# Four graph layers on one core: when kept pieces of the adjacency matrix are loaded, and one inversion chain in place of two

### Which function is being tuned?

```python
def message(X, H):                        # first layer
    msg = H.T @ X
    inv_deg = 1.0 / H.sum(axis=0)
    inv_deg = where(isinf(inv_deg), 0.0, inv_deg)
    return msg * inv_deg[:, None]
...
h = maximum(layernorm(x), 0);  x = x + message(h, adj)
h = maximum(layernorm(x), 0);  x = x + conv1(h, adj, weight)     # relu(D (adj+I) D h W)
h = maximum(layernorm(x), 0);  x = x + conv2(h, adj, W, b)       # relu(D (adj+I) D (h W.T + b))
h = maximum(layernorm(x), 0);  x = x + rounds(h, v, adj, adj, ...)   # v = mlp(adj @ u); u = mlp(adj @ v); three times
```

### Which lines change?

Two things are changed. First, the times at which kept pieces are loaded: the two of the first superchunk are loaded in pass 0's second superchunk instead of its first, and the six others at every sixteenth piece of pass 1, from index 13 (the fourteenth piece) on, instead of at every ninth from index 4 (the fifth) on. The first of these six loads waits for the end of pass 0, and the queue issues in order. Second, VectorE's inversion of the column sums runs as one chain for both halves of a superchunk: two reciprocals, and then one instruction for each of three steps, instead of four instructions for each half. `add_message`, which reads the result, waits on the one semaphore.

```diff
-        inv_step = sems("inv_step", 2)
+        inv_step = sem("inv_step")
...
-                    if s == 0 and k in KEPT:
+                    if s == 1 and k in KEPT:
                         load_kept(KEPT.index(k))
...
                 for k in range(KT):
-                    if p == 1 and (s * KT + k) % 9 == 4 and len(KEPT) + (s * KT + k) // 9 < SC * len(KEPT):
+                    if p == 1 and (s * KT + k) % 16 == 13 and len(KEPT) + (s * KT + k) // 16 < SC * len(KEPT):
                         eng.wait_ge(pieces_used, FIRST)
-                        load_kept(len(KEPT) + (s * KT + k) // 9)
+                        load_kept(len(KEPT) + (s * KT + k) // 16)
...
             def invert_col_sums(h, G, s):
 
+                if h == 1:
+                    return
                 eng.wait_ge(pieces_used, (G + 1) * PER)
-                if h == 0 and s > 0:
+                if s > 0:
                     eng.wait_ge(split_summed, s)
-                eng.reciprocal(inv_raw[:, h, :], node_sums(s, h)).then_inc(inv_step[h], 1)
-                eng.wait_ge(inv_step[h], 4 * G + 1)
-                eng.tensor_scalar(inv_cap[:, h, :], inv_raw[:, h, :], 3.4028234e38, -3.4028234e38,
-                                  ALU.min, ALU.max).then_inc(inv_step[h], 1)
-                eng.wait_ge(inv_step[h], 4 * G + 2)
-                eng.tensor_tensor(inv_fin[:, h, :], inv_raw[:, h, :], inv_cap[:, h, :], ALU.is_equal)\
-                   .then_inc(inv_step[h], 1)
-                eng.wait_ge(inv_step[h], 4 * G + 3)
-                eng.tensor_tensor(inv_deg[:, h, :], inv_fin[:, h, :], inv_cap[:, h, :], ALU.mult)\
-                   .then_inc(inv_step[h], 1)
+                for half in range(2):
+                    op = eng.reciprocal(inv_raw[:, half, :], node_sums(s, half))
+                op.then_inc(inv_step, 1)
+                raw, cap, fin, deg = (t[:, :, :].rearrange("p h q -> p (h q)") for t in (inv_raw, inv_cap, inv_fin, inv_deg))
+                eng.wait_ge(inv_step, 4 * G + 1)
+                eng.tensor_scalar(cap, raw, 3.4028234e38, -3.4028234e38, ALU.min, ALU.max).then_inc(inv_step, 1)
+                eng.wait_ge(inv_step, 4 * G + 2)
+                eng.tensor_tensor(fin, raw, cap, ALU.is_equal).then_inc(inv_step, 1)
+                eng.wait_ge(inv_step, 4 * G + 3)
+                eng.tensor_tensor(deg, fin, cap, ALU.mult).then_inc(inv_step, 1)
 
             def add_message(h, G, s):
 
-                eng.wait_ge(inv_step[h], 4 * G + 4)
+                eng.wait_ge(inv_step, 4 * G + 4)
```

### What did one profiled run look like?

The page is one execution under the profiler, slowest core; times in us unless marked ns, Lnnn a source line. Parts: engine busy times, 40 slices in busy tenths (PEclk is TensorE's granted clock), DMA queues, the critical chain, the costliest instruction groups (busy, mean ns, idle before and its releaser), DMA issues.

```text
span 1585.7 us, 22896 instructions
## 1 busy us (share of the span) xinstructions
PE 1567.7 (99%) x7991; PEld 1335.1 (84%) x7991; DVE 1356.6 (86%) x1785; ACT 1232.6 (78%) x1616; POOL 129.5 (8%) x121
## 2 busy tenths in 40 slices
PE   7999999999999999999999999999999999999998
PEld 7999996888888888888888888888888888888886
DVE  5477779999999999988988888888898888988886
ACT  7766767778877787778887788887787877887775
POOL 2200131220602202000000000000000000000000
PEclk9999999999999999999999999999999999999999
DMA  9999979999899999999999999999999999999994
GB/s 367 341 324 312 313 276 409 356 326 341 293 344 333 314 348 330 339 328 324 329 335 327 322 333 324 332 332 326 324 324 333 329 334 322 327 327 328 350 353 136
DMA packets 149589, 518.03 MB, mean 327 GB/s; under 512 B 16208, under 2 KB 24400, under 8 KB 149472
## 3 DMA queue, kind: packets, MB, share of 16 engines
q1 hardware_dynamic: 141072, 512.03, 91.4%
q10 hardware_dynamic: 7920, 3.93, 0.8%
q0 software_dynamic: 480, 0.59, 0.1%
HBM read 514.40 MB, written 2.10 MB: 326 GB/s over the span
## 4 chain that ended last, share of the span: by engine, by line
PE 95%; DVE 3%; issue 1%; DMA 1%; ACT 0%; POOL 0%; SPq 0%; DVEq 0%; ACTq 0%; POOLq 0%
PE ps L946 25%; PE ps L933 24%; PE ps L936 24%; PE ps L902 11%; PE ps L1031 2%; DVE lo L653 2%; PE ps L1014 1%; PE ps L1013 1%; PE ps L1012 1%; PE ps L909 1%; PE ps L911 1%; PE ps L914 1%; PE ps L996 0%; DVE rows L580 0%; PE ps L975 0%
## 5 line engine op out<-in xcount | busy, mean ns | idle before, releaser
L653 DVE TENSOR_TENSOR lo<-ring,hi 128x1024 fp32r<-128x1024 f32 x840 | 1003.3, 1228 | 133.4 <-ACT hi L417 105.3
L417 ACT ACTIVATE hi<-ring 128x1024 fp32r<-128x1024 f32 x840 | 825.6, 1055 | 37.0 <-POOL ring L863 18.8
L933 PE MATMUL ps<-hi,h_lo 128*128 128x512 f32 x1792 | 560.3, 394 | 0.7 <-ACT hi L417 0.7
L946 PE MATMUL ps<-lo,h_hi 128*128 128x512 f32 x1792 | 554.1, 390 | 2.8 <-DVE lo L653 2.2
L936 PE MATMUL ps<-hi,h_hi 128*128 128x512 f32 x1792 | 552.6, 390 | 0.0
L946 PEld LDWEIGHTS ps<-lo,h_hi 128*128 128x128 f32 x1792 | 334.4, 188 | 78.9 <-DVE lo L653 10.1
L936 PEld LDWEIGHTS ps<-hi,h_hi 128*128 128x128 f32 x1792 | 336.4, 188 | 70.9
L933 PEld LDWEIGHTS ps<-hi,h_lo 128*128 128x128 f32 x1792 | 329.9, 188 | 64.7 <-ACT hi L417 1.1
L902 PE MATMUL ps<-kept,ring 128*128 128x129 f32 x1472 | 181.8, 277 | 8.9 <-ACT kept L362 8.9
L902 PEld LDWEIGHTS ps<-kept,ring 128*128 128x128 f32 x1472 | 179.4, 193 | 8.9 <-issue 8.9
L496 ACT ACTIVATE rows<-ps,mb 128x512 f32<-128x512 f32 x120 | 82.7, 690 | 132.7 <-PE ps L946 75.7
(11 more groups left out here) (99 smaller groups left out, 771.9 us busy)
## 6 DMA issues: line engine op xcount, KB each, us to landing
ring<-in_adj_t SPq DMA_DIRECT2D x840, 512.0 KB, 5.2
ring<-in_adj SPq DMA_DIRECT2D x128, 512.0 KB, 5.2
kept<-in_adj_t SPq DMA_DIRECT2D x8, 512.0 KB, 8.4
out<-xs ACTq DMA_DIRECT2D x8, 256.0 KB, 4.8
xs<-in_x ACTq DMA_DIRECT2D x7, 256.0 KB, 11.5
xs<-in_x SPq DMA_DIRECT2D x1, 256.0 KB, 3.6
mw<-in_L_gnn_uv_W POOLq DMA_DIRECT2D x3, 64.0 KB, 5.4
h_next<-in_L_gnn_vu_W POOLq DMA_DIRECT2D x2, 64.0 KB, 5.5
```

The costliest lines, as they stand in the source:

```text
L417: eng.activation(hi[:, k % HI, :], piece_source(k, s, G), ACT.Copy).then_inc(hi_ready, 1)
L653: eng.tensor_tensor(lo[:, k % LO, :], piece_source(k, s, G), hi[:, k % HI, :].bitcast(F32), ALU.subtract).then_inc(lo_ready, 1)
L933: eng.matmul(acc(s % 2, h), b[:, k, :], hi[:, k % HI, h * BANK:(h + 1) * BANK], start=first, stop=False)
L946: op = eng.matmul(acc(s % 2, h), a[:, k, :], lo[:, k % LO, h * BANK:(h + 1) * BANK], start=False, stop=last)
```

### How fast was the old version?

| | before |
|---|---|
| median of 3 runs | 1587.58 us (1587.24 to 1587.69) |
| profiled execution: its time, its span | 1587.52 us, 1585.7 us |
| TensorE busy (share of the span) | 1567.7 us (99%) |
| VectorE busy | 1356.6 us (86%) |
| ScalarE busy | 1232.6 us (78%) |
| granted TensorE clock | 1.0 |
| moved by DMA, over the span | 518.03 MB, mean 327 GB/s |
| slice 7 of 40 (238 to 278 us) | 409 GB/s, the highest of all slices |

### Did it help?

Run time stayed within half a per cent, down by 0.27%.

| | before | after |
|---|---|---|
| median of 9 runs each, side by side | 1587.44 us (1587.07 to 1587.69) | 1583.32 us (1582.42 to 1584.07) |
| ratio, 95% interval | | 0.9973 [0.9964, 0.9982] |
| profiled execution: its time, its span | 1587.52 us, 1585.7 us | 1583.03 us, 1581.2 us |
| VectorE instructions in the trace | 1785 | 1773 |
| slice 7 of 40 | 409 GB/s | 373 GB/s |

The kernel is 4.1 us (0.27%) faster. The granted clock is 1.0 in both traces.

A forecast was written before the change was run, and what follows sets the result against it. TensorE was taken to set the time nearly everywhere. At the second pass's start, 5.3 us of VectorE idle time plus 0.5 us of inversion made 5.8, taken as 5.6: 1582.0 us, range 1580.4 to 1584.6.

The forecast's parts named there:

- Main cause: Start of the second pass: the load queue stands still 9.5 us, VectorE then idles, and TensorE loses 8.2 us.
- One detail: Start of the second pass: with the wait moved to the fourteenth piece, pieces five to ten are loaded during the first pass.
- Side effects of the loads: Kept loads moved within the first pass or spread to every sixteenth piece: no effect, the ring being filled ten pieces ahead.
- The chain: Inversion near the second pass's start: five instructions take about 0.8 us instead of 1.37 for eight, gaining 0.5 us.
- the three other places where it runs: The inversion elsewhere in the kernel: TensorE does not wait for it there, so nothing is gained.
- The idle term: VectorE early in the second pass: idle stretches of 3.83 and 1.44 us go, bringing low parts and TensorE 5.3 us earlier.

### Why was the prediction right, and which of its terms were not?

The prediction said 1582.0 us, a gain of about 5.6, and the kernel took 1583.32 us, a gain of 4.1, inside the range of 1580.4 to 1584.6.

**Main cause: right.** The prediction put the gain on the load queue. Before, the queue stood for 9.5 us at the fifth piece of the second pass, because the kept load there waited for the first pass's end and the queue issues in order. The ring's next pieces came late, VectorE idled 3.83 and 1.44 us for want of high parts, and it could not make that up for 30 us, since it also carried the message's tail; TensorE waited for the low parts. After the change VectorE is busy 32.76 of the 33.07 us that TensorE takes to piece 22 of the second pass (before: 32.62 of 38.31), so it has no slack there. With the six kept loads of the second pass put off by nine pieces, as dense as before, and nothing else changed, the kernel took 1582.71 us (ratio 0.9968 [0.9955, 0.9980]), the whole gain. With the wait alone put back into the changed kernel it took 1586.57 us (ratio 0.9991 [0.9982, 1.0000]).

One detail was off: the prediction has pieces five to ten loaded during the first pass. They are issued as it ends, but GpSimd still waits until 227.75 and 229.04 us for the sixth and seventh to land (its timeline below), and the second pass begins at 227.88. VectorE does not wait for them.

**Side effects of the loads: right.** The prediction expected nothing from the two loads moved within the first pass and from spreading the others. The first alone: 1587.58 us, ratio 0.9998 [0.9989, 1.0007]. For the second, the kernel with dense loads and two chains takes 33.69 us over the second pass's first 22 pieces and the changed one 33.07: the difference, 0.62, is the 0.61 by which the chain is shorter, so the spacing is worth nothing there.

**The chain: this step failed.** The prediction counted 0.5 us for five instructions in place of eight. VectorE does save 0.61 us (1.37 to 0.76) where the chain runs, and with the one chain alone TensorE gets 0.52 us by piece 22 of the second pass. But that kernel takes 1587.70 us against 1587.88, ratio 1.0000 [0.9991, 1.0008], an interval too wide to show half a microsecond, and its trace shows 0.38 of the 0.52 us given back between piece 22 and the next pass. A gain in one stretch was counted as a gain at the end. In the changed kernel the same stretch costs 0.49 us (160.71 against 160.22): 0.29 between pieces 112 and 116, beside an idle time of VectorE that only the kernels with one chain have (last section), and 0.20 between pieces 80 and 90, for which no cause was found. That the chain gains nothing in the three other places where it runs was right: with the one chain alone the second pass begins at 227.62 us, before at 227.63.

**The idle term: too large by 0.65 us.** The prediction took 5.3 us of idle time as saved whole, with each low part at its old duration. With the kept loads put off and both chains kept, piece 22 of the second pass comes 4.62 us earlier (33.69 us after piece 0 instead of 38.31); with the 0.61 of the chain that makes the changed kernel's 5.24. The trace of the changed kernel shows VectorE slowed where it now runs while GpSimd adds the identity to diagonal pieces. VectorE's low parts from 225 to 233 us, before and after (durations in ns: min/median/max), and GpSimd's timeline after:

```profile
L653 DVE TENSOR_TENSOR lo<-ring,hi x4: 1218/1221/1226, 225.6 to 229.1; 128x1024 fp32r<-128x1024 f32 x4
```

```profile
L653 DVE TENSOR_TENSOR lo<-ring,hi x6: 1210/1346/1517, 225.9 to 232.7; 128x1024 fp32r<-128x1024 f32 x6
```

```profile
224.18 2.12 POOL L865 TENSOR_TENSOR ring<-ring,ident 128x128 f32<-128x128 f32 x5
227.75 1.09 POOL L865 TENSOR_TENSOR ring<-ring,ident 128x128 f32<-128x128 f32 x1 [1.45 <-DMA ring<-in_adj_t]
229.04 2.68 POOL L865 TENSOR_TENSOR ring<-ring,ident 128x128 f32<-128x128 f32 x2 [0.20 <-DMA ring<-in_adj_t]
```

Three of the seven low parts up to the chain took 1.48 to 1.52 us instead of 1.21 to 1.22 (those that start at 225.9, 229.9 and 231.3), and all three began while an addition ran; before, one did. Two more at 0.27 us each make 0.54. A small instruction beside the addition of 227.75 took 0.42 us instead of 0.16, another 0.26 (`deg_pow`; rows of before and after):

```profile
227.90 0.16 DVE L702 TENSOR_TENSOR deg_pow<-deg_pow,deg_pos 128x4 f32<-128x4 f32 x1
```

```profile
228.44 0.42 DVE L704 TENSOR_TENSOR deg_pow<-deg_pow,deg_pos 128x4 f32<-128x4 f32 x1
```

In all, VectorE works 9.13 us from its first low part of the pass to the chain (225.87 to 235.00), where before it worked 8.48 (225.62 to 239.37, less 5.27 of idle time): 0.65 more. That is less than the 0.80 of the durations, since instructions that follow one another overlap a little. That they are slowed by GpSimd was read from the overlap; no run took the additions away. The Trainium skill, "SBUF — State Buffer", section "SBUF: two separate sides", states that VectorE and GpSimd share a pair of ports which one instruction holds whole, also a VectorE instruction with two SBUF inputs against a GpSimd one that reads SBUF. The trace agrees in direction: GpSimd's additions that began while a low part ran took 1.09 us and about 1.3 (two in 2.68). In the kernel before, one took 0.46 us where VectorE sat idle, and one 1.40 us beside a low part (rows of its GpSimd timeline):

```profile
232.58 0.46 POOL L863 TENSOR_TENSOR ring<-ring,ident 128x128 f32<-128x128 f32 x1 [6.94 <-DMA ring<-in_adj_t]
...
236.96 1.40 POOL L863 TENSOR_TENSOR ring<-ring,ident 128x128 f32<-128x128 f32 x1 [0.81 <-DMA ring<-in_adj_t]
```

**The sum as it came out.** In the two traces: 5.24 us gained between pieces 0 and 22 of the second pass (predicted: 5.8, rounded down to 5.6), 0.49 given back by the next pass, 0.25 lost by a later beginning of the second pass. That 0.25 is there in full 15 us into the run, before the first load that the change moves (issued at 22.4 us before), so it does not come from the change; other traces vary by more. This makes 4.5 us, as the spans have it (1585.7 to 1581.2). The medians differ by 4.1.

### What carries over to other kernels?

A load queue issues in order, so a load that must wait stops the loads behind it (here for 9.5 us): put it where its wait is already met, and look in the queue's own waits for one long wait among many short ones. Where two engines run at nearly the same pace, a short idle stretch of the feeding engine is paid nearly in full by the one that sets the end (here 5.27 us of idle time cost 4.62); to see it, compare the starts of successive pieces, not busy shares. A saving in one stretch counts only when the trace shows it still there at the end.

### What was not expected of the hardware?

VectorE and GpSimd slowed each other: a low part of 1.22 us took 1.48 to 1.52, an addition of 0.46 us 1.1 to 1.4. That the overlap is the cause was not tested by a run.

In all three kernels with one chain, VectorE sits idle for 0.46 us between two small instructions during pass 1's last superchunk (`mean_var`, then `var_eps`); in the three with two chains it is 0.11 us, though these instructions are the same. The row after:

```profile
398.26 0.17 DVE L574 TENSOR_SCALAR var_eps<-mean_var 128x4 f32<-128x4 f32 x1 [0.46 <-DVE mean_var L568]
```

VectorE's stream has 12 instructions fewer ahead of that point. TensorE's pieces 112 to 116 of pass 1, which run beside it, take 5.84 to 5.86 us in the three kernels with one chain and 5.54 to 5.57 in the others: 0.3 us of what the chain had saved is lost there. What causes the idle time was not settled.
